# Two-stage attention on one core: two small DMA hops move to GpSimd's queue, the event table is reset, and the last batch gets its own blocks

### What does this kernel compute?

```python
q, k, v = Wq @ x + bq, Wk @ ctx + bk, Wv @ ctx + bv        # 256 x 512 each, 16 heads of 16
attn = softmax(where(mask, (q * scale)^T k, -inf))         # per head, 512 x 512
mean, ex2 = attn @ v, attn @ (v * v)
std = sqrt(relu(ex2 - mean * mean))
x1 = (instance_norm(x, mask) * std + mean) * mask
q2, k2, v2 = W1q @ x1 + b1q, W1k @ ctx + b1k, W1v @ ctx + b1v   # 32, 32, 256 channels
out = v2 @ softmax(q2^T k2)^T + x1
```

### Which lines change?

- The store and load of the shift rows and the store of the inverses are issued by GpSimd instead of SyncE, between its elementwise operations.
- `AT`, `UNITS` and `STACK_LOADS` (the blocks of events, of `att` units and of stack loads) have new numbers.
- The last batch has a table of its own, `AT_LAST`. Behind the last iteration with scores, fillers are put into the three slots of the ring instead of `spare`; `o2` is then not split over two blocks. Its result is stored in two halves.
- The first q parts are stored, and the first half of the first q stack loaded, by ScalarE's queue, while SyncE does the same for k; both stand ahead of the loop over blocks. ScalarE also loads the second batch's ctx there.

```diff
-UNITS = (2, 1, 2, 1, 2, 1, 1, 2, 1, 0, 1, 1, 1, 2, 1, 3, 0, 3, 1, 2, 2, 2)
+UNITS = (2, 1, 2, 1, 2, 1, 1, 1, 2, 1, 0, 1, 1, 2, 1, 3, 0, 2, 2, 2, 2, 2)
...
 AT = {
-    ("k", 0): -42, ("k", 1): -30, ("q", 0): -27, ("q", 1): -25, ("shift", 0): -4, ("shift", 1): 8, ("v", 0): -7,
-    ("v", 1): -6, ("k2", 0): 25, ("v2", 0): 33, ("v2", 1): 34, ("q2", 0): 40, ("s2", 0): 42, ("s2", 1): 43,
+    ("k", 0): -42, ("k", 1): -30, ("q", 0): -27, ("q", 1): -26, ("shift", 0): -4, ("shift", 1): 7, ("v", 0): -7,
+    ("v", 1): -6, ("k2", 0): 25, ("v2", 0): 33, ("v2", 1): 34, ("q2", 0): 41, ("s2", 0): 42, ("s2", 1): 43,
...
-    "x mask": 39, "scale 1": 46, "store k": -30, "store q": -22, "store shift 0": -4, "store shift 1": 8,
-    "load shift 0": -2, "load shift 1": 10, "gather dens": 22, "gather mean": 26, "gather ex2": 24,
-    "store inv": 26, "load inv": 29,
+    "x mask": 38, "scale 1": 46, "store k": -33, "store q": -25, "store shift 0": -4, "store shift 1": 6,
+    "load shift 0": -1, "load shift 1": 11, "gather dens": 23, "gather mean": 23, "gather ex2": 23,
+    "store inv": 27, "load inv": 27,
 }
...
-STACK_LOADS = {0: {-28: 1, -26: 1, -24: 2, -21: 2, -20: 3, -19: 3},
-               1: {-19: 1, -18: 1, -17: 1, -16: 2, -15: 1, -13: 1, -12: 2, -10: 1, -9: 1, -7: 1}}
+AT_LAST = {
+    ("k2", 0): 25, ("v2", 0): 29, ("v2", 1): 34, ("q2", 0): 41, ("s2", 0): 42, ("s2", 1): 42, ("s2", 2): 44,
+    ("s2", 3): 45, ("t2", 0): 48, ("t2", 1): 48, ("o2", 0): 50, ("o2", 1): 53, "mask": 23, "x sums 0": 25,
+    "x sums 1": 29, "mean^2": 33, "sqrt": 37, "scale 0": 46, "result": 54, "mask x 0": 23, "mask x 1": 24,
+    "invert": 28, "stats": 29, "mean": 30, "ex2": 32, "var": 33, "x scale": 37, "x shift": 37, "x mask": 38,
+    "scale 1": 46, "gather dens": 23, "gather ex2": 23, "store inv": 30, "load inv": 27, "sqrt x": 36,
+}
+
+STACK_LOADS = {0: {-28: 1, -26: 3, -23: 1, -22: 1, -21: 2, -20: 1, -18: 3},
+               1: {-17: 1, -16: 4, -15: 1, -13: 2, -12: 2, -9: 1, -6: 1}}
...
+        def load_first(eng, n):
+
+            eng.wait_ge(*((consts, CONSTS[0]), (ones_made, ONES[0]))[n])
+            eng.sem_inc(turns, 1)
+            eng.wait_ge(*parts_out[n].after(0, 32))
+            for load in range(2 * len(Q_PARTS)):
+                load_part(eng, 0, 0, n, load)
+            if n == 1:
+                eng.wait_ge(maskrow_out, 16)
+                load_mask_rows(eng, 0, 0)
+
+        def home(b, kind, d, n):
+            return slot(kind, d, n)[:, 0, :] if b >= BATCHES else spare
...
+            store_parts(1, 0, 0)
+            load_first(sp, 1)
...
+                dst = claim(kind, d, n)[:, 0, :] if b >= BATCHES else claim_spare(kind, d, n)
...
+            for half in range(2):
+                act.wait_ge(*rest_made[0].after(0, half + 1))
+                act.dma_start(parts_dram[0][0][:, half * P:half * P + P, :].rearrange("s p t -> p s t"),
+                              splits[0][:, half, :, :].bitcast(fp32)).then_inc(parts_out[0].sem, 16)
+            load_first(act, 0)
...
-            act.wait_ge(*result_out.after(B, 0))
+            for half in range(CH):
+                act.wait_ge(*result_made.after(BATCHES - 1, half + 1))
+                act.dma_start(out[BATCHES - 1, half * P:half * P + P, :], x1[:, half, :]).then_inc(result_out.sem, 16)
+            act.wait_ge(*result_out.after(BATCHES, 16))
...
+            def store_shift(d, p, half):
+                pool.wait_ge(*neg2.after(d, half + 1))
+                pool.sem_inc(turns, 1)
+                pool.wait_ge(*shift_out[half].after(d, 0))
+                pool.dma_start(shift_dram[half][p].rearrange("s r i -> r s i"), neg_max[:, :, :].bitcast(fp32))\
+                    .then_inc(shift_out[half].sem, 16)
+
+            def load_shift(d, p, half):
+                pool.wait_ge(*shift_out[half].after(d, 16))
+                pool.sem_inc(turns, 1)
+                pool.wait_ge(*shift_in[half].after(d, 0))
+                for a in range(2):
+                    src = shift_dram[half][p][:, 16 * a:16 * a + 16, :]
+                    pool.dma_start(q_stack[p][STRIP * a + ROW_MAX:STRIP * a + ROWS, 4 * half:4 * half + 4, :].bitcast(fp32),
+                                 src.rearrange("s (h q) i -> s h (q i)", q=KB)).then_inc(shift_in[half].sem, 16)
```

More of the change, by code:

```diff
@@ L50 @@
+STACK_LOADS = {0: {-28: 1, -26: 3, -23: 1, -22: 1, -21: 2, -20: 1, -18: 3},
+               1: {-17: 1, -16: 4, -15: 1, -13: 2, -12: 2, -9: 1, -6: 1}}
 assert all(sum(_by.values()) == 4 * len(Q_PARTS) for _by in STACK_LOADS.values())
+assert all(_t[_e] >= AT["gather dens"] for _t in (AT, AT_LAST) for _e in ("gather mean", "gather ex2") if _e in _t)
+assert all(_t[f"{_e} 0"] <= _t[f"{_e} 1"] for _t in (AT, AT_LAST) for _e in ("mask x", "x sums", "scale"))
 BIG = {AT["t2", _n] % BLOCKS: ("t2", -(AT["t2", _n] // BLOCKS), _n) for _n in range(2)}
-SHIFTS = {AT["shift", _n] % BLOCKS: ("shift", -(AT["shift", _n] // BLOCKS), _n) for _n in range(2)}
@@ L74, with exists, when, due @@
 assert len(PAIR_END) == HALF
-FIRST, LAST = -2, B + 1
+BATCHES = B
+FIRST, LAST = -2, BATCHES + 1
+def exists(d):
+    return 0 <= d < BATCHES
 def behind(event, other):
     return -((AT[other] - AT[event]) // BLOCKS) - 1
[L83 to L90, removed]
+def when(event, d):
+    return AT_LAST[event] if d == BATCHES - 1 and event in AT_LAST else AT[event]
+def due(b, t, event):
+    for d in (b - AT[event] // BLOCKS, BATCHES - 1):
+        if exists(d) and divmod(when(event, d), BLOCKS) == (b - d, t):
+            return d
+    return None
@@ L91, in due, with due_at @@
+def due_at(b, t, block):
+    if t != block % BLOCKS:
         return None
-    d = b - when // BLOCKS
+    d = b - block // BLOCKS
     return d if exists(d) else None
[L96 to L104, removed]
-START = [("k", 0, 0), ("k", 0, 1), ("q", 0, 0), ("q", 0, 1)]
-SEQUENCE = START + in_order(JOBS)
-SPARE_SEQUENCE = [_job for _job in in_order(SPARE_JOBS) if _job not in START]
@@ L113, in due_at_start, with block_jobs, fillers @@
-def due_at_start(b, t):
-    kind, off, n = FILLERS[t]
-    return (kind, b + off, n) in START
+JOBS_BESIDE = [_job for _job in AT if isinstance(_job, tuple) and _job[0] not in ("t2", "shift")]
+def block_jobs(b, m):
+    if b >= BATCHES:
+        return [("t2", due(b, m, ("t2", n)), n) for n in range(2) if due(b, m, ("t2", n)) is not None]
+    return [(kind, b + off, n) for kind, off, n in BLOCK_JOBS[m] if exists(b + off)]
+def fillers(b, m):
+    jobs = [(kind, due(b, m, (kind, n)), n) for kind, n in JOBS_BESIDE if due(b, m, (kind, n)) is not None]
+    return [job for job in jobs if job not in START]
@@ new lines, in rests, with shifts @@
+def rests(b, m):
+    if b >= BATCHES or m not in O2_REST or not exists(b + O2_REST[m][0]):
+        return []
+    return [(b + O2_REST[m][0], O2_REST[m][1])]
+def shifts(b, m):
+    return [("shift", due(b, m, ("shift", n)), n) for n in range(2) if due(b, m, ("shift", n)) is not None]
+START = [("k", 0, 0), ("k", 0, 1), ("q", 0, 0), ("q", 0, 1)]
+SEQUENCE, SPARE_SEQUENCE = list(START), []
+for _b in range(FIRST, LAST + 1):
+    for _m in range(BLOCKS):
+        SEQUENCE += block_jobs(_b, _m) + (fillers(_b, _m) if _b >= BATCHES else []) + shifts(_b, _m)
+        SPARE_SEQUENCE += fillers(_b, _m) if _b < BATCHES else []
@@ L249, in build, with load_part, load_mask_rows @@
         max2_done, sum2_inv, probs2_made = Tally("max2_done", KB), Tally("sum2_inv", 1), Tally("probs2_made", 2)
+        def load_part(eng, d, half, n, load):
+            a, j = divmod(load, 3)
+            part, row, ch = (Q_PARTS, K_PARTS)[n][j], STRIP * a + D * j, P * a + P // 2 * half
+            eng.dma_start((q_stack, k_stack)[n][d % 2][row:row + D, 4 * half:4 * half + 4, :].bitcast(fp32),
+                          parts_dram[n][d % 2][part, ch:ch + P // 2, :].rearrange("(h d) t -> d h t", d=D))\
+                .then_inc(stack_in[half].sem, 16)
+        def load_mask_rows(eng, d, half):
+            for row in (ROW_MASK, STRIP + ROW_MASK):
+                eng.dma_start(k_stack[d % 2][row:row + 1, 4 * half:4 * half + 4, :].bitcast(fp32),
+                              maskrow_dram[d:d + 1, :].unsqueeze(1).to_broadcast([1, HALF // 2, T]))\
+                    .then_inc(maskrow_in[half].sem, 16)
+        def load_first(eng, n):
[9 more added lines that the diff above has]
+            return slot(kind, d, n)[:, 0, :] if b >= BATCHES else spare
         def slot(kind, d, n):
@@ L288, in load_stack @@
                     sp.wait_ge(*parts_out[1].after(d, 32))
-                here = slice(half * HALF // 2, half * HALF // 2 + HALF // 2)
                 if first == 6:
                     sp.wait_ge(*maskrow_in[half].after(d, 0))
[L292 to L295, removed]
+                    load_mask_rows(sp, d, half)
                 for load in range(first, first + count):
-                    n, a, j = 1 - load // 6, load // 3 % 2, load % 3
                     if load == 6:
```

(132 more changed lines are left out.)

179 lines of the change are left out of this document (88 added, 91 removed).

### Where does the old version spend its time?

One profiled execution on the slowest core, in us unless ns is written; L12 is line 12 of the kernel. 1 busy time (PEld: TensorE's weight loads), 2 busy tenths in 40 slices (PEclk: granted clock), 3 DMA queues, 4 the chain that ended last, 5 costly groups with the idle time before them and its releaser, 6 DMA issues.

```text
span 1467.1 us, 16794 instructions
## 1 busy us (share of the span) xinstructions
PE 1356.3 (92%) x5600; PEld 521.5 (36%) x5600; DVE 909.6 (62%) x1062; ACT 918.5 (63%) x1298; POOL 166.6 (11%) x124
## 2 busy tenths in 40 slices
PE   3899799999989999999999999999999999989965
PEld 1333233433334343333334333333433333333332
DVE  4765565666656666766666666666666666666332
ACT  2266477575656757666676756667575666757742
POOL 5102011110101101010111101011010101000000
PEclk8799899999999999999999999999999999999986
DMA  8544546464563645445464644647454464722120
GB/s 212 146 111 136 111 138 142 121 132 125 141 120 128 154 134 127 130 137 123 142 153 124 134 119 133 128 133 155 128 129 128 132 129 118 151 86 78 50 82 15
DMA packets 111382, 183.83 MB, mean 125 GB/s; under 512 B 19488, under 2 KB 24624, under 8 KB 111168
## 3 DMA queue, kind: packets, MB, share of 16 engines
q1 hardware_dynamic: 82880, 131.36, 37.7%
q10 hardware_dynamic: 28416, 51.39, 11.9%
HBM read 121.84 MB, written 60.85 MB: 125 GB/s over the span
## 4 chain that ended last, share of the span: by engine, by line
PE 78%; DMA 11%; ACT 5%; DVE 3%; issue 2%; SPq 1%; POOL 0%; ACTq 0%; DVEq 0%; POOLq 0%
PE att L566 30%; PE spare L452 10%; PE ring L539 10%; PE spare L473 9%; PE ring L553 9%; DMA shift<-neg_max 6%; PE spare L479 5%; PE ring L490 2%; DMA q_stack<-shift 2%; PE spare L515 2%; ACT probs L615 1%; DVE row_max L906 1%; ACT probs L732 1%; DMA inv_dram<-dens 1%; SPq L302 1%
## 5 line engine op out<-in xcount | busy, mean ns | idle before, releaser
L906 DVE TENSOR_REDUCE row_max<-ring 128x2 f32<-128x1024 f32 x512 | 611.4, 1221 | 302.5 <-PE ring L553 298.7
L615 ACT ACTIVATE probs<-ring 128x1024 f32<-128x1024 f32 x512 | 505.9, 1022 | 141.2 <-PE ring L539 140.6
L566 PE MATMUL att<-probs,values 128*33 128x512 f32 x2048 | 514.8, 613 | 0.4
L539 PE MATMUL ring<-q_stack,k_stack 51*128 51x512 f32 x1024 | 229.9, 447 | 44.2 <-DMA q_stack<-shift 38.6
L553 PE MATMUL ring<-k_stack,q_stack 49*128 49x512 f32 x1024 | 231.8, 450 | 19.0 <-DMA q_stack<-parts_q 11.3
L566 PEld LDWEIGHTS att<-probs,values 128*33 128x33 f32 x2048 | 92.8, 110 | 233.4 <-issue 226.7
L539 PEld LDWEIGHTS ring<-q_stack,k_stack 51*128 51x128 f32 x1024 | 97.6, 187 | 171.1 <-DVE row_max L906 79.1
L553 PEld LDWEIGHTS ring<-k_stack,q_stack 49*128 49x128 f32 x1024 | 99.3, 190 | 126.7 <-issue 84.4
L479 PE MATMUL spare<-probs2T,values 128*128 128x512 f32 x256 | 127.7, 624 | 4.0 <-issue 2.3
L806 POOL TENSOR_TENSOR split_k<-split_k 128x512 fp32r<-128x512 f32 x32 | 40.7, 1273 | 659.4 <-ACT split_k L700 659.4
L691 ACT ACTIVATE raw<-att 128x512 f32<-128x512 f32 x128 | 77.5, 605 | 9.7 <-PE att L566 9.5
(11 more groups left out here) (78 smaller groups left out, 988.8 us busy)
## 6 DMA issues: line engine op xcount, KB each, us to landing
k_stack<-parts_k SPq DMA_DIRECT2D x192, 128.0 KB, 5.6
q_stack<-parts_q SPq DMA_DIRECT2D x192, 128.0 KB, 5.0
moments_dram<-raw SPq DMA_DIRECT2D x256, 66.0 KB
xs<-x_dram ACTq DMA_DIRECT2D x32, 512.0 KB, 4.9
parts_k<-split_k SPq DMA_DIRECT2D x32, 512.0 KB, 3.2
parts_q<-split_q SPq DMA_DIRECT2D x32, 512.0 KB, 4.4
ctx_v<-ctx_dram ACTq DMA_DIRECT2D x32, 512.0 KB, 4.2
ctx_k<-ctx_dram ACTq DMA_DIRECT2D x16, 512.0 KB, 3.6
```

The costliest lines, as they stand in the source:

```text
L539: last = nc.tensor.matmul(ps[:, a, :], k_stack[p][rows, h, kb * P:kb * P + P], q_stack[p][rows, h, :], start=True, stop=True)
L566: last = nc.tensor.matmul(att[STRIP * a:STRIP * a + COLS, :], values[p][:, kb, HALF * a + h, :], probs[h % 2][:, kb, a, :], start=(kb == 0 ...
L615: nc.scalar.activation(probs[h % 2][:, kb, :, :], slot("st", b, t), ACT.Exp, scale=SCALE).then_inc(exp_done.sem, 1)
L906: nc.vector.reduce_max(row_max[:, t // 16, :, t % 16], slot("mx", d, t), axis=AX.X).then_inc(max_done.sem, 2)
```

### What were the times without the change?

| | before |
|---|---|
| median of 3 executions | 1470.92 us (1466.69 to 1482.29) |
| profiled execution, time / span | 1468.88 us / 1467.1 us |
| TensorE (PE) busy | 1356.3 us (92%) |
| VectorE (DVE) busy | 909.6 us (62%) |
| ScalarE (ACT) busy | 918.5 us (63%) |
| GpSimd (POOL) busy | 166.6 us (11%) |
| the chain that ended last, by engine | PE 78%, DMA 11%, ACT 5%, DVE 3%, issue 2% |
| PE busy in 0 to 60 us / 60 to 1380 us / 1380 to 1467 us | 32.85 / 1238.95 / 55.56 us |

### What happened to the run time?

Slower: a run takes 2.2% more time than it did.

The changed kernel takes 1500.88 us, the median of 4 executions (1499.55 to 1508.63), against 1468.81 us for the kernel before, run beside it: a ratio of 1.0216, with a 95% interval of 1.0136 to 1.0295. The profiled execution took 1499.76 us, its span is 1498.0 us.

The account below looks back on a forecast made before the run. TensorE was taken to bound the middle, busy 1356 of 1467 us, so only its waits could go: 25 us middle, 7 start, 13 end, sum 45, of which 40 kept, giving 1431 us, range 1408 to 1460 us.

Parts of the forecast that it names:

- the middle term: Middle: two thirds of the 38.6 us that first score matmuls wait for shift rows go, 25 us gained.
- The start: Start: the q store leaves earlier from a second queue, so first maxima begin sooner than 34.63 us; 7 us gained.
- The end: End: earlier ex2 chain, three slots for stage two's score pieces (4 us) and halved result store; 13 us gained.
- the chain ahead of it: End: the 12 us chain from batch 15's ex2 to the q2 projection begins 5 to 9 us sooner.
- The product that was to come sooner: End: batch 15's ex2 on VectorE, waiting for batch 14's second result at 1419.28 us; its chain 5 to 9 us sooner.
- The way to the other side: Shift loads: GpSimd's in-order issue lands each 4 us later, 60 us less 20, giving 1511 us; slower by over 1%: 0.08.

### Why was the prediction wrong?

**Main cause.** The kernel became slower because the small round trip of the shift rows (store to DRAM, load back) left SyncE's queue for GpSimd's. With that trip alone put back on SyncE, at its old distances in blocks, and all the rest of the change kept, the kernel took 1438.9 us, 0.970 times the kernel before, instead of 1500.9 us (1.022 times). With the three hops alone (this store and load, and the store of the inverses) moved to GpSimd in the kernel before, that kernel went from 1481.3 to 1516.9 us.

**The step that failed** was the middle term, 25 us of gain, with its reason that the trip would "no longer stand behind the stack loads that SyncE issues". It did not stand behind them: SyncE issued the store 0.10 us after the negation and the load 0.09 us after the store had landed (medians). The trip of a batch's second half, from negation to matmul, took 8.95 us because its store took 6.3 us to land and its load 2.3. On SyncE's queue the halt for the store also kept SyncE from issuing more bulk loads, so that the load went out with some 140 KB of other traffic beside it. On a queue of its own the trip lost this shelter: some 960 KB ran beside the load, which took 5.4 us to land, and the whole trip went to 14.3 us (medians). The runs show that it is the traffic. Making SyncE halt until that load had landed, in the kernel before with the hops on GpSimd, brought the load from 4.4 to 2.8 us and the time from 1516.9 to 1495.6. Moving the changed kernel's stack loads behind the trip brought the store from 7.5 to 2.5 us and the load from 5.4 to 2.7, on GpSimd's queue (the late loads then made a wait of their own). The 32 KB store of the inverses took 9.7 us on GpSimd's queue and 10.3 on SyncE's among bulk loads, 1.8 and 1.5 without them. This fits what the Trainium skill states in "DMA: Bandwidth & Descriptors", section "Issuing engines are not separate DMA queues": transfers started from any engine end on the same 16 DMA engines and interleave there. This case shows the price: 1.9 us for GpSimd's store of shift rows with little beside it (the first half of the last batch), 7.5 us among the stack loads.

The 25 us were there to be had by another way: with the trip on SyncE and the rest of the change kept, the waits for it fell from 38.6 us before to 12.6 us, and the time, 1438.9 us, lies in the range that was forecast. What did that was the rest of the change, its new blocks above all, not the queue.

**The slower queue itself** is the smaller part. GpSimd issued 0.62 us after the negation and 0.57 us after the landing, SyncE 0.10 and 0.09: 1.0 us in each trip, of the 5.3 us by which it grew. The Trainium skill, in "DMA: Bandwidth & Descriptors", section "Latency and other measured facts", gives a first byte after about 1 us for GpSimd's transfers and about 0.6 us for SyncE's. The traces' packets show a difference of that kind: with nothing beside it, the first packet of the inverses' store began 1.20 us after the start of its issue on GpSimd and 0.85 us after it on SyncE (medians). With the hops alone on GpSimd and SyncE halted through the load, 15.9 us of the 35.6 us lost were left; that holds this part, but also the price of the added halt.

**What the wait costs** was under-counted. The forecast counted it as idle time alone, but the granted clock fell after it: behind a wait of 4.51 us for shift rows, in the changed kernel's batch 3, the granted clock was 0.50 (1.2 GHz) for some 6 us, then 0.98. The windows in and behind that wait:

```profile
363.00:367.50 4.50, 0.03 (x2) 0.00 (x0) 1.52 (x2) 0.00 (x0) 0.00 (x0) 0.94 1.07 200
367.50:373.50 6.00, 5.96 (x15) 3.14 (x16) 3.15 (x3) 1.97 (x2) 0.00 (x0) 0.50 0.24 93
373.50:382.00 8.50, 8.50 (x44) 3.67 (x43) 4.14 (x4) 5.23 (x7) 0.00 (x0) 0.98 0.23 62
```

Putting the trip back on SyncE took 62.3 us off the span (1498.0 to 1435.7): 32.0 us of waits for shift rows, and 30.7 us of TensorE's busy time (1366.4 to 1335.7 us) for the same matmuls. So removing these waits was worth about twice their length. The factor is not fixed: with the hops alone moved in the kernel before, 36.8 us more of these waits came with 10.8 us more busy time.

**The new blocks** did help the trip: they put 12.5 us of the schedule between the negation and the waiting matmul instead of 6.7 (14.3 less the wait of 1.8, and 8.95 less 2.2), and the longer trip used them up: from batch 1 to batch 14 the waits for the trip came to 37.7 us, against 37.1. They cost waits of score matmuls for row maxima, 20.6 us against 3.1, which stayed (19.5 us) with the trip on SyncE. In the changed kernel 13.9 us of them stand at one place, the score matmul of step 14 of a batch's 32 (counted from 0), ten times. Why there was not isolated. They fell to 3.7 us with the stack loads moved late, where VectorE's wait for the inverses also fell from 43.4 to 17.1 us; that the same traffic is behind both is likely, not shown.

**The start**, forecast 7 us sooner, lost 17.2 us up to batch 1, so this term failed too. The first q load did go out on a queue of its own, but ran beside the loads of the second half and took 12.2 us instead of 6.6; with the old start put back the first row maximum came 4.4 us sooner (one execution). The first shift trip, on GpSimd, then took 9.7 us from negation to matmul where it had taken 4.4. What the trip's move accounts for there is open: with the hops alone moved to GpSimd in the kernel before, it took 10.3 us and batch 1 began 7.6 us later, but on SyncE, in the new order, it still took 9.1.

**The end** was right in kind and too large: 8.6 us instead of 13. The stage from the q2 projection on gave 6.0 us, the chain ahead of it 2.6 instead of 5 to 9. The product that was to come sooner, of ex2 with the inverses, still starts behind the second result of batch 14, 25.8 us after the last score matmul against 25.2.

**The way to the other side** that was named (GpSimd late between its own operations, 1511 us) came near in time by luck, not in mechanism: in the changed kernel GpSimd issued within 0.7 us, and the transfers themselves were slow.

### What carries over to other kernels?

Before giving a small latency-bound transfer a queue of its own, look whether its issue is late at all, and at what the old queue does while it waits: a queue that halts for the transfer also holds back its bulk loads, and the new queue frees them to run beside it. Schedule the bulk loads around the small transfer, or keep it on the queue that issues them, and move the wait's block together with the queue, since a table tuned for one (the new blocks with the hops on SyncE: 1574.0 us) can be far off for the other. Price a wait of a TensorE-bound kernel with the clock that it costs, not by its idle time alone.

### What did the hardware show that was not expected?

- The granted clock fell to 0.50 behind a single wait of 4.51 us in a kernel whose TensorE is busy 91%; with most of such waits gone it stood at 1.00 on the mean from 228 to 1300 us. The Trainium skill names these two levels in "TensorE: Matmul & The Clock Gate", section "What's actually happening"; the trace agrees (0.50 and 1.00).
- Issuing one of the two loads of the shift rows kept GpSimd for 0.51 us (median), SyncE for 0.25; a store 0.61 against 0.31 us.
- The store of the inverses landed in 1.8 us instead of 10.3 (median) in the changed kernel, which looks like a gain of its new queue and is not: moved to GpSimd alone, at its old block, it still took 9.7 us, and on SyncE at its new block, with nothing beside it, 1.5. What the queue changed was the issue, 0.6 us after the reciprocal on GpSimd instead of 4.4 in SyncE's old order; at the new block SyncE issued it after 0.1 us.
